# Softmax denominators of an attention stage inverted as 16 columns through DRAM, and the division moved into the next stage

**Profile.** The page is one execution under the profiler, slowest core; times in us unless marked ns, Lnnn a source line. Parts: engine busy times, 40 slices in busy tenths (PEclk is TensorE's granted clock), DMA queues, the critical chain, the costliest instruction groups (busy, mean ns, idle before and its releaser), DMA issues. The chain is left out here.

```text
span 2058.9 us, 29589 instructions
## 1 busy us (share of the span) xinstructions
PE 1822.6 (89%) x10496; PEld 1272.6 (62%) x10497; DVE 1038.7 (50%) x1987; ACT 729.2 (35%) x1058; POOL 594.2 (29%) x528
## 2 busy tenths in 40 slices
PE   6999979984999989998999949599999999999970
PEld 5888868972444434444444337477877877878750
DVE  5666654214676656675677138724143244141418
ACT  3222224320054434543544623414144244142411
POOL 2422210002166545654666826300000000000015
PEclk9999999995599989997999979799999999999995
DMA  5222234446600060051000076524141342240118
GB/s 206 73 72 97 75 130 150 171 160 137 138 17 6 1 154 6 6 122 38 7 6 11 6 260 221 209 76 151 37 153 63 120 158 106 78 153 31 36 64 282
DMA packets 106703, 205.24 MB, mean 100 GB/s; under 512 B 11648, under 2 KB 45568, under 8 KB 103424
## 3 DMA queue, kind: packets, MB, share of 16 engines
q1 hardware_dynamic: 82640, 126.41, 20.5%
q0 software_dynamic: 17792, 67.11, 8.8%
q10 hardware_dynamic: 6192, 10.69, 1.4%
HBM read 135.89 MB, written 68.16 MB: 99 GB/s over the span
## 5 line engine op out<-in xcount | busy, mean ns | idle before, releaser
L1321 DVE TENSOR_REDUCE sa_piece_max<-sa_psM 128x1 f32<-128x512 f32 (+3 forms) x640 | 376.6, 605 | 217.7 <-PE sa_psM L1189 138.4
L1287 POOL TENSOR_TENSOR sa_pair_sum<-sa_probs 128x512 f32<-128x512 f32 (+1 forms) x320 | 370.1, 1168 | 286.0 <-ACT sa_probs L1261 285.2
L1261 ACT ACTIVATE sa_probs<-sa_psS 128x1024 f32<-128x1024 f32 (+1 forms) x320 | 298.8, 941 | 412.3 <-PE sa_psS L1215 236.2
L1189 PE MATMUL sa_psM<-sa_k_st,sa_q_st 96*128 96x512 f32 (+3 forms) x640 | 297.3, 478 | 46.7 <-DVE sa_maskT L1310 16.4
L1189 PEld LDWEIGHTS sa_psM<-sa_k_st,sa_q_st 96*128 96x128 f32 x640 | 133.6, 210 | 250.9 <-DVE sa_piece_max L1321 187.6
L1210 PE MATMUL sa_psS<-sa_q_st,sa_k_st 97*128 97x512 f32 (+1 forms) x640 | 224.3, 425 | 20.3 <-DMA sa_q_st<-sa_shift 19.7
L2044 DVE TENSOR_TENSOR ex_inner<-ex_gate,ex_psU 128x512 f32<-128x512 f32 x72 | 49.3, 686 | 249.5 <-PE ex_psU L159 249.5
L1230 PE MATMUL sa_psO<-sa_probs,sa_v 128*32 128x512 f32 (+1 forms) x1280 | 161.2, 577 | 0.3 <-ACT sa_den L1268 0.3
L1210 PEld LDWEIGHTS sa_psS<-sa_q_st,sa_k_st 97*128 97x128 f32 x640 | 125.8, 205 | 49.8 <-DMA sa_q_st<-sa_shift 15.7
L1889 POOL DMA_DIRECT2D raw_g<-L_ffn_WgT_in x7 | 5.3, 761 | 457.2 <-DVE ex_lo_g L2034 457.2
L2048 DVE TENSOR_TENSOR ex_innerT_lo<-ex_psT,ex_innerT_hi 128x512 fp32r<-128x512 f32 x72 | 46.3, 685 | 168.5 <-ACT ex_innerT_hi L1980 168.5
(11 more groups left out here) (254 smaller groups left out, 3453.3 us busy)
## 6 DMA issues: line engine op xcount, KB each, us to landing
raw_g<-L_ffn_WgT_in POOLq DMA_DIRECT2D x8, 2048.0 KB, 9.0
raw_u<-L_ffn_WuT_in POOLq DMA_DIRECT2D x8, 2048.0 KB, 9.7
raw_d<-L_ffn_WdT_in POOLq DMA_DIRECT2D x8, 2048.0 KB, 11.3
ex_x<-rows_dram SPq DMA_DIRECT2D x44, 256.0 KB, 2.7
outs_dram<-la_zeros SPq DMA_DIRECT2D x8, 1280.0 KB, 5.6
outs_dram<-ex_y ACTq DMA_DIRECT2D x36, 256.0 KB, 2.0
sa_k_st<-k_hi_dram SPq DMA_DIRECT2D x32, 256.0 KB, 10.8
sa_q_st<-q_hi_dram SPq DMA_DIRECT2D x32, 256.0 KB, 13.4
```

Of the source, the lines that this page charges most:

```text
L1189: ins = nc.tensor.matmul(bank[:, 0:width], q_st[own][j][0:R, tile * P:(tile + 1) * P], k_st[own][j][0:R, p * QB:p * QB + width], start=Tru ...
L1261: nc.scalar.activation(probs[i % 2][j][:, :, first:QB], psS[u % 2][:, :, first:QB], ACT.Exp, scale=SCALE).then_inc(probs_ready, 1)
L1287: nc.gpsimd.tensor_tensor(pair_sum[i % 2][j][:, first:QB], probs[i % 2][j][:, 0, first:QB], probs[i % 2][j][:, 1, first:QB], ALU.add).then ...
L1321: nc.vector.reduce_max(piece_max[:, j, t, p:p + 1], psM[at % 2][:, 0:width], AX_X).then_inc(max_taken, 1)
```

**Starting point.**

| what | us |
|---|---|
| time, median of 3 runs | 2057.07 (2050.28 to 2063.81) |
| the profiled execution: its own time / its span | 2060.62 / 2058.9 |
| TensorE busy (share of the span) | 1822.6 (89%) |
| VectorE busy | 1038.7 (50%) |
| ScalarE busy | 729.2 (35%) |
| GpSimd busy | 594.2 (29%) |

**Computes.**

```python
def _L0_ffn_ref(x, Wq, Wk, Wv, Wo, w_ln1, w_ln2, Wr, Wg, Wu, Wd):
    xn = _rmsnorm(x, w_ln1)
    q, k, v = ...                          # 16 heads of 32 each
    attn = jnp.einsum('bqhd,bkhd->bhqk', q, k) * scale
    attn = jnp.where(causal[None, None], attn, -jnp.inf)
    attn = jax.nn.softmax(attn, axis=-1)
    h = jnp.einsum('bhqk,bkhd->bqhd', attn, v).reshape(b, s, hid)
    x = residual + h @ Wo.T
    xn = _rmsnorm(x, w_ln2)
    return x + _moe(xn.reshape(-1, hid), Wr, Wg, Wu, Wd).reshape(b, s, hid)

x = L0_attn_x
x = _layernorm(x + _L0_attn_ref(x, ...), axis=-1)
x = _layernorm(x + _L0_ffn_ref(x, ...), axis=-1)
```

**Patch.** The softmax stage stores the undivided sums of values to `hT`, and one row of denominators for each head. It loads these 2048 numbers of a block back as 128 partitions x 16, inverts them in one instruction, and stores the inverses to DRAM. The route stage loads the inverses of each tile, spread over the 32 partitions of each head, and GpSimd multiplies the tile by them before it is split.

```diff
+        self.den, self.inv = (scratch(n, [G * NQ, HG * QB]) for n in ("den", "inv"))
 # softmax_plan
             if before[1] == 0 and (p > 1 or not first):
-                behind[0].append(("finish", ended))
-                for c in range(HG - 1):
-                    behind[c + 1].append(("invert", ended, c))
+                behind[0] += [("finish", ended), ("store", ended)]
+                behind[2].append(("columns", ended))
             elif before[1] == 1 and (ended >= 0 or not first):
-                behind[0].append(("invert", ended, HG - 1))
-                behind[2].append(("store", ended))
+                behind[1].append(("invert", ended))
 ...
     if last:
-        plan += [("finish", NQ - 1)] + [("invert", NQ - 1, c) for c in range(HG)] + [("store", NQ - 1)]
+        plan += [(kind, NQ - 1) for kind in ("finish", "store", "columns", "invert")]
 # softmax_attention, SyncE
                         elif item[0] == "store":
                             q = item[1]
                             of = n if q >= 0 else n - 1
-                            reach(sp, hT_ready, n, NQ, q + 1)
+                            reach(sp, sums_out, n, NQ, q + 1, 2)
                             sp.dma_start(g.hT[bass.ds(of * P, P), q % NQ * QB:(q % NQ + 1) * QB], hT[q % 2][:]).then_inc(hT_stored[q % 2], 16)
+                            sp.dma_start(block_row(g.den, of, q).rearrange("o (j c) -> (o j) c", j=HG), den[::D, :]).then_inc(den_stored, 16)
+                        elif item[0] == "columns":
+                            q = item[1]
+                            of = n if q >= 0 else n - 1
+                            reach(sp, den_stored, n, NQ, q + 1, 16)
+                            reach(sp, inv_ready, n, NQ, q)
+                            sp.dma_start(den_cols[:], block_row(g.den, of, q).rearrange("o (p c) -> (o p) c", p=P)).then_inc(cols_loaded, 16)
                             if q < 0 and not last:
 
                                 load(n + 1, 1 - b)
+                        elif item[0] == "invert":
+                            q = item[1]
+                            of = n if q >= 0 else n - 1
+                            reach(sp, inv_ready, n, NQ, q + 1)
+                            sp.dma_start(block_row(g.inv, of, q).rearrange("o (p c) -> (o p) c", p=P), inv_cols[:]).then_inc(inv_stored, 16)
 # softmax_attention, ScalarE
-                            reach(act, hT_ready, n, NQ, q)
+                            if q >= 1 or q < 0 or not isinstance(n, int) or n:
+                                reach(act, hT_stored[q % 2], n, NQ // 2, q // 2, 16)
+                            reach(act, den_stored, n, NQ, q, 16)
                             reach(act, sums_done, n, PAIRS, (q + 1) * (q + 2) if q >= 0 else 0)
-                            nc.scalar.copy(values[:], psO[:]).then_inc(sums_out, 1)
+                            nc.scalar.copy(hT[q % 2][:], psO[:]).then_inc(sums_out, 1)
                             nc.scalar.copy(den[:], psD[:]).then_inc(sums_out, 1)
 # softmax_attention, GpSimd
-                            nc.gpsimd.tensor_tensor(hT[q % 2][:], values[:], inv[:], ALU.mult).then_inc(hT_ready, 1)
 # softmax_attention, VectorE
-                            reach(dve, hT_ready, n, NQ, q)
-                            reach(dve, sums_out, n, NQ, q + 1, 2)
-                            nc.vector.reciprocal(inv[:, cols], den[:, cols]).then_inc(inv_ready, 1)
+                            reach(dve, inv_stored, n, NQ, q, 16)
+                            reach(dve, cols_loaded, n, NQ, q + 1, 16)
+                            nc.vector.reciprocal(inv_cols[:], den_cols[:]).then_inc(inv_ready, 1)
 # route, SyncE
                     sp.dma_start(hT[b][:], g.hT.rearrange("(k p) t -> p k t", p=P)[:, :, bass.ds(c * P, P)]).then_inc(loaded[b], 16)
+                    for k in range(KT):
+                        heads = g.inv[bass.ds(k * NQ + n + o // TQ, 1), :].rearrange("o (j t) -> (o j) t", j=HG)
+                        sp.dma_start(inv[b][:, k, :], heads[:, o % TQ * P:(o % TQ + 1) * P].unsqueeze(1)
+                                     .to_broadcast([HG, D, P])).then_inc(loaded[b], 16)
                     sp.dma_start(x1[b][:], g.x1[bass.ds(c * P, P), :]).then_inc(loaded[b], 16)
 # route, ScalarE
-                    act.wait_ge(loaded[b], 32 * (n + o // BUFS + 1))
+                    act.wait_ge(scaled, c + 1)
 # route, GpSimd
+                def scale(n, o):
+                    c, b = BUFS * n + o, o % BUFS
+                    pool.wait_ge(loaded[b], 16 * LOADS * (n + o // BUFS + 1))
+                    nc.gpsimd.tensor_tensor(hT[b][:], hT[b][:], inv[b][:], ALU.mult).then_inc(scaled, 1)
+
                 def front(n, o):
                     c, b = BUFS * n + o, o % BUFS
+                    if left(n, o + 1):
+                        scale(n, o + 1)
                     reuse(pool, x12_stored[b], n, o, 16)
 ...
+                scale(0, 0)
                 pool.wait_ge(set_up, SET_UP)
```

More of the change, by code:

```diff
@@ L1071, in softmax_attention @@
         shift = sb("shift", [HG * TQ, P], F32R)
-        values = sb("values", [P, QB])
         den = sb("den", [P, QB])
-        inv = sb("inv", [P, QB])
+        den_cols = sb("den_cols", [P, HG * QB // P])
+        inv_cols = sb("inv_cols", [P, HG * QB // P])
         hT = [sb(f"hT{b}", [P, QB]) for b in range(2)]
@@ L1097, in softmax_attention @@
         sums_out = sem("sums_out")
+        den_stored = sem("den_stored")
+        cols_loaded = sem("cols_loaded")
         inv_ready = sem("inv_ready")
-        hT_ready = sem("hT_ready")
+        inv_stored = sem("inv_stored")
         hT_stored = [sem(f"hT_stored{b}") for b in range(2)]
@@ L1112, in span, with block_row @@
             return 2 * P if i == 2 * (q % NQ) + 1 else 0
+        def block_row(ap, n, q):
+            at = n * NQ + q % NQ
+            return ap[bass.ds(at, 1), :]
         def reach(eng, sem, n, count, at, per=1):
@@ L1169, in _ @@
                     sp.wait_ge(hT_stored[b], 16 * G * NQ // 2)
+                sp.wait_ge(inv_stored, 16 * G * NQ)
             @block.tensor
@@ L1335, in group @@
                         elif kind == "invert":
-                            cols = slice(item[2] * P, (item[2] + 1) * P)
-                            reach(dve, hT_ready, n, NQ, q)
-                            reach(dve, sums_out, n, NQ, q + 1, 2)
-                            nc.vector.reciprocal(inv[:, cols], den[:, cols]).then_inc(inv_ready, 1)
+                            reach(dve, inv_stored, n, NQ, q, 16)
+                            reach(dve, cols_loaded, n, NQ, q + 1, 16)
+                            nc.vector.reciprocal(inv_cols[:], den_cols[:]).then_inc(inv_ready, 1)
                 run(dve, group)
@@ L1378, in route @@
         hT = [sb(f"hT{b}", [P, KT, P]) for b in range(BUFS)]
+        inv = [sb(f"inv{b}", [P, KT, P]) for b in range(BUFS)]
         hT_hi = sb("hT_hi", [P, KT, P], F32R)
@@ L1413, in route @@
         loaded = [sem(f"loaded{b}") for b in range(BUFS)]
+        scaled = sem("scaled")
         hT_hi_ready = sem("hT_hi_ready")
@@ L1450, in route @@
         SET_UP = 4
+        LOADS = KT + 2
         def run(eng, front, step):
```

**Outcome.** The kernel now needs 2.2% more time.

| | before | after |
|---|---|---|
| time, median of 4 runs each, us | 2059.31 (2050.28 to 2063.81) | 2103.09 (2102.45 to 2104.46) |
| ratio, 95% interval | | 1.0219 (1.0182 to 1.0256) |
| span of the profiled execution, us | 2058.9 | 2101.7 |
| first instruction of the route stage (VectorE), us from the start | 1198.5 | 1203.2 |
| first matmul of the experts, us from the start | 1327.0 | 1370.8 |

The kernel became 44 us slower, twice the 22 us that were forecast. The last two lines of the table say where: the softmax stage ends 4.7 us later, the route stage grows from 128.5 to 167.6 us, by 39.1 us, and from the first matmul of the experts to the end nothing is added (731.9 us before, 730.9 after).

A forecast was written before the change was run, and what follows sets the result against it. The prediction took TensorE to set the pace through softmax attention. From 2057 us it added 20 for the column wait, took off 6 for freed VectorE time, added 7 for the route stage and 1 for the stage change: 2079 us, between 2056 and 2098.

The forecast's parts named there:

- the route stage's term: Route stage: four more issues and a multiply ahead of the first tile, 3 us, plus 4 us for later tiles: +7.
- the stage change: Passage from the softmax stage to the route stage: it costs 1 us more.
- the column wait: Softmax stage, two head groups: VectorE stands about 19 us, TensorE 17.5, for denominators behind group loads; 10 us each, +20.
- the old wait: Softmax stage before the change: TensorE's 7.6 us wait for shift transfers behind the next group's loads, forecast to go.
- The freed VectorE time: Softmax stage: 59.7 us of VectorE time go beside TensorE's work, worth about 6 us less.
- The other side: Softmax stage: column load not held up, TensorE gains half of 59.7 us; 2034 us; faster by over 1%: chance 0.12.

**Why the prediction was right in its direction and half the size.**

**The main cause.** The kernel became slower by 44 us (2059.31 to 2103.09) because the route stage, which works through 16 tiles of 128 tokens, grew by 39.1 us, from 128.5 to 167.6. Two things make it up. One is a ring through GpSimd's program: the multiply of a tile stands behind the two indirect DMAs that send an earlier tile's rows to the experts' lists, these wait for slot numbers from VectorE, and VectorE computes the next slot numbers only after it has split the tile that was just multiplied. Ten tiles went from 5.51 to 7.39 us each, 18.8 us. With GpSimd's multiply by ones put alone into the kernel before, with no load added, a tile took 7.22 us and the stage 21.0 us more. With the multiply only moved a tile earlier in GpSimd's program, the ten tiles of the changed kernel took 9.8 us less, 5.5 of it in the first nine; then every multiply waited for its loads. What the granted clock adds, 0.77 in these tiles instead of 0.94, no run separates. In the changed kernel the multiply starts 0.03 us after the second indirect DMA ends (1281.62 + 1.26, and 1282.91), though no tile of data ties them. The Trainium skill says of ScalarE, VectorE and GpSimd that their queues are strictly first in, first out ("PSUM — Partial Sum Buffer", Engine vs sequencer instructions). The trace agrees by these 0.03 us. The other is the start: the third tile's multiply waited 17.26 us for its loads, which ran beside the first expert's 6 MB, and the start of the stage took 20.2 us more. With the loads of the spread inverses put alone into the kernel before, the start took 16.1 us more; with the expert matrices moved to the last tiles of the changed kernel, the wait was 0.43 us and the start 1.8 us above before.

**The step that failed: the route stage's term.** The prediction gave the stage 7 us: 3 us for four more issues of 0.45 us and a multiply of 1.28 us ahead of the first tile, and an estimate of 4 us for the tiles behind it. The four issues took 3.38 us, and ScalarE's first split began 11.86 us into the stage instead of 7.48: the first tile cost 4.4 us instead of 3. The 4 us for the other tiles became some 35. The multiply was priced as 1.28 us of an engine with room, and its place in GpSimd's program was not followed round to what waits for it; the loads were priced by their issue, and not by what they share the DMA engines with.

**What was luck.** Softmax attention, with the stage change, was to cost 15 us more (20 - 6 + 1) and cost 4.7; the route stage was to cost 7 and cost 39.1. The two errors, 10 us too much and 32 too little, partly hide each other in the total. The direction was right, but the column wait, which was to bring it, brought the smaller part.

**The wait in the softmax stage: right, and priced too high.** The stage works on four groups of heads, each in four blocks of queries, and in two of the groups SyncE also loads what the next group needs. It was forecast that VectorE would stand about 19 us and TensorE 17.5 us there, for the load of the denominators as columns, which SyncE issues behind the next group's loads. It was 17.46 and 15.46 us. The forecast took the difference to the old wait of 7.6 us, 10 us a group, as the loss. The groups lost 1.9 and 2.8 us. Behind the old wait work began again at 761.6 us, at a granted clock of 0.50 (1.2 of 2.4 GHz), and the clock was back at 1.00 at 782: 20 us of work at half speed. Behind the new one work began at 759.6 and the clock was back at 765, so 5 us of it: 7.62 us plus half of 20 against 15.46 plus half of 5 makes 17.6 against 18.0. With the group loads moved behind the round trip both the wait and the low clock were gone, the two groups took 157.2 and 157.8 us instead of 174.1 and 174.3, and the softmax stage ended 36.2 us earlier. So a wait's price includes the clock behind it, and with it the short wait and the long cost nearly the same here.

**The freed VectorE time: worth nothing, not 6 us.** From the end of block 0 to that of block 3 of the first group, where no load is in the way, 141.5 us were needed before and 141.6 after, though 12 reciprocals of 0.94 us had gone. The reason given for a small gain, that TensorE's matmuls ran on beside the reciprocals, fits that. The 59.7 us of VectorE time were also not all freed, as the 16 new reciprocals take 3.9 of them back.

**The stage change** was forecast at 1 us more. From the last copy of the denominators to the route stage's first instruction it took 9.65 us before and 8.22 us after, 1.4 us less, as four reciprocals and a multiply had stood there one behind the other.

**The other side.** The way to a faster kernel was that the column load would not be held and that TensorE would gain half of 59.7 us. With the load not held, the kernel took 2064.55 us in one run, beside one of 2052.77 of before, whose runs lie between 2050.28 and 2063.81. In the profiles the softmax stage then ended 31.5 us earlier than before the change, and the route stage was 35.5 us longer: the gain in the softmax stage was real, but it was the wait of the kernel before that went, not the reciprocals, and the route stage ate it.

**What to carry to other kernels.**

Before an operation is put on an engine with idle time, follow its place in that engine's program: what stands ahead of it, what that waits for, and whether this in turn waits for the new operation; if so, the sum of the ring can set the time of a turn, however idle the engine is (GpSimd was busy for 48.86 of 74 us in the tiles that took 7.39 us). A load that is added to a prefetch has to be priced with everything that runs on the DMA engines and stands ahead in the same issue queue at that moment, and a wait of TensorE with the granted clock of the work that follows. In a prediction, the stage that a change moves work into deserves the same look at its chain as the one it takes work out of.

**What the runs showed of the hardware.**

SyncE's issue of the inverse store, 0.34 us as a rule, took 19.37 us behind the 25 loads of a group (7.3 MB), and a later, small transfer in the same program, the load of the columns, was not issued until 757.22 us. Four issues of a tile's spread loads took 15.28 us at the start of the route stage beside the expert matrices, and 3.82 us at the same tile when those came later. The Trainium skill says that each DMA engine goes round between the queues that have work for it, packet by packet ("DMA: Bandwidth & Descriptors", Queues, rings and completion order). The two issue times are in line with such sharing; the order of the packets no run here shows.

The price of a TensorE wait did not grow with its length here. A wait of 7.62 us and one of 15.46 us at the same place each had the granted clock at 0.50 behind them, for 20 us of work in the one case and for 5 us in the other, and a group with either took 15 and 17 us more than one without such a wait (172.3, 174.1 and 157.2 us). The second group with loads shows the same: waits of 7.48 and 15.71 us, with some 19 and 5 us of work at 0.50 behind them.
